# The first keys, the constants and the first loads of a two-layer attention kernel in another order

**Trace summary.** The page is one execution under the profiler, slowest core; times in us unless marked ns, Lnnn a source line. Parts: engine busy times, 40 slices in busy tenths (PEclk is TensorE's granted clock), DMA queues, the critical chain, the costliest instruction groups (busy, mean ns, idle before and its releaser), DMA issues. The chain is left out here.

```text
span 1388.3 us, 22400 instructions
## 1 busy us (share of the span) xinstructions
PE 1296.0 (93%) x7670; PEld 625.3 (45%) x7670; DVE 846.7 (61%) x1601; ACT 787.5 (57%) x1490; POOL 592.6 (43%) x707
## 2 busy tenths in 40 slices
PE   3799999999999999999999999999999999999998
PEld 1322335444454544445444444323233233888887
DVE  3887866465565655655565565678778784344442
ACT  1277675555545555555555555576767778444443
POOL 6454453635436454454534543334433203543440
PEclk8699999999999999999999999999999999999999
DMA  5454542322413224232141321435435331000000
GB/s 153 95 130 134 136 121 62 88 48 84 101 55 89 44 74 102 64 89 50 63 100 47 90 59 53 100 105 146 125 89 123 107 83 56 26 30 16 31 16 31
DMA packets 107251, 111.62 MB, mean 80 GB/s; under 512 B 19840, under 2 KB 86144, under 8 KB 107136
## 3 DMA queue, kind: packets, MB, share of 16 engines
q1 hardware_dynamic: 95872, 93.11, 26.9%
q10 hardware_dynamic: 11264, 17.05, 3.6%
HBM read 63.21 MB, written 46.66 MB: 79 GB/s over the span
## 5 line engine op out<-in xcount | busy, mean ns | idle before, releaser
L841 DVE TENSOR_REDUCE nmax<-ps 128x1 bf16<-128x512 f32 x1024 | 652.7, 687 | 388.0 <-PE ps L508 386.4
L721 ACT ACTIVATE probs<-ps 128x512 f32<-128x512 f32 x1024 | 551.5, 597 | 430.6 <-PE ps L523 428.9
L537 PE MATMUL ps_o<-probs,v_sb 128*32 128x512 f32 x2048 | 272.9, 604 | 10.1 <-ACT oraw L754 6.4
L640 PE MATMUL ps<-w,hT 128*128 128x256 f32 x1536 | 244.7, 293 | 15.1 <-DVE x_sb L894 6.7
L640 PEld LDWEIGHTS ps<-w,hT 128*128 128x128 f32 x1536 | 201.3, 188 | 94.0 <-issue 71.7
L508 PE MATMUL ps<-stack 48*128 48x512 f16 x1024 | 216.6, 384 | 21.7 <-DMA stack<-img 16.4
L622 PE MATMUL ps<-xnTf,w 128*128 128x512 f32 x768 | 207.9, 406 | 4.5 <-ACT probs L721 3.4
L523 PE MATMUL ps<-stack 49*128 49x512 f16 x1024 | 203.5, 386 | 4.6 <-ACT probs L721 3.8
L523 PEld LDWEIGHTS ps<-stack 49*128 49x128 f16 x1024 | 49.8, 93 | 315.7 <-issue 168.4
L622 PEld LDWEIGHTS ps<-xnTf,w 128*128 128x128 f32 x768 | 134.7, 188 | 50.8 <-issue 17.7
L773 ACT ACTIVATE h<-ps,b 128x512 f32<-128x512 f32 x128 | 88.3, 690 | 97.3 <-PE ps L622 77.0
(11 more groups left out here) (81 smaller groups left out, 1074.5 us busy)
## 6 DMA issues: line engine op xcount, KB each, us to landing
img<-qhl SPq DMA_DIRECT2D x192, 128.0 KB
stack<-img SPq DMA_DIRECT2D x64, 384.0 KB, 5.9
oscr<-oraw ACTq DMA_DIRECT2D x64, 256.0 KB, 3.9
cT<-in_ctx SPq DMA_DIRECT2D x16, 512.0 KB, 3.7
rbc<-rscr SPq DMA_DIRECT2D x32, 256.0 KB
num<-oscr SPq DMA_DIRECT2D x32, 256.0 KB
x_sb<-in_x SPq DMA_DIRECT2D x8, 512.0 KB, 4.7
wraw<-in_L_ffn_w SPq DMA_DIRECT2D x32, 128.0 KB, 3.6
```

Source lines behind the costliest of these rows:

```text
L537: last = pe.matmul(ps_o[32 * j:32 * (j + 1), :], v_sb[:, r % 2, kt * H + (g % TB) * G + j, :], probs[:, n % 3, j, :], start=(kt == 0), sto ...
L640: last = pe.matmul(ps_y[:, tt // 2, tt % 2, :], hT[:, c % 2, a, tt * P:(tt + 1) * P], w2[:, b, c, :], start=(c == 0 and m == 0 and tt % 2 ...
L721: act.activation(probs[:, e % 3, j, :], ps[:, BANK["e", g, kt, j], :], ACT.Exp, scale=1.0 / DH**0.5).then_inc(kdrained, 1)
L841: dve.tensor_reduce(nmax[:, g % 2, c:c + 1], ps[:, BANK["s", g, qt, pair, a], :], AX_X, ALU.max).then_inc(qdrained, 1)
```

**Timings so far.**

| What | us |
|---|---|
| median of 3 runs (lowest to highest) | 1390.05 (1389.8 to 1390.79) |
| the profiled execution's own time | 1390.4 |
| its span in the profile | 1388.3 |
| TensorE busy, share of the span | 1296.0, 93% |
| VectorE busy | 846.7, 61% |
| ScalarE busy | 787.5, 57% |
| GpSimd busy | 592.6, 43% |
| first statistics start, first normalisation (GpSimd) starts | 4.79, 6.80 |
| GpSimd's idle time ahead of the first normalisation | 4.57 |
| last operation of the mask work (kept_all) starts, lasts | 21.27, 0.14 |
| memsets of spread and penT; each of the two selects of spread | 0.95 each; 1.04 each |
| last half of the first keys (1.15 us) starts | 26.15 |
| second load of the stack is issued | 45.03 |

**Task.**

```python
def attention(q, k, v, mask):                 # one layer; H = 16 heads of 16
    qh, kh, vh = heads(q @ wq.T + bq), heads(k @ wk.T + bk), heads(v @ wv.T + bv)
    scores = einsum('bhqd,bhkd->bhqk', qh, kh) / sqrt(16)
    scores = where(mask == 0, -1e9, scores)   # the first layer alone; one mask for all
    return merge(einsum('bhqk,bhkd->bhqd', softmax(scores), vh)) @ wo.T + bo

def ffn(x):                                   # first layer
    top = top_k(softmax(x @ router_w.T + router_b), 4)     # 4 of 16 blocks of 64 hidden columns
    return (relu(x @ w1.T + b1) * blocks(top)) @ w2.T + b2

x = x + attention(layernorm(x), ctx, ctx, mask)
x = x + ffn(layernorm(x))
x = x + attention(layernorm(x), ctx, ctx, None)
x = x + gelu_ffn(layernorm(x))
```

**Change tried.**

- The first half of the first run's keys is projected in slot 4 of step STATS, ahead of the tokens' transposes, on TensorE, ScalarE and GpSimd; its halves come first in the order of `parts` (`place_of`), and are stored and loaded ahead of the queries'.
- GpSimd sets the key rows of `stack` (to a constant), `spread` and `penT` ahead of the tokens; the memset of `v_sb` is cut in two halves, one at TURN and one at step 0, and the first addition of the output bias moves to step 0.
- The first queries' `parts` wait for `rowany` (the third operation of the mask work) instead of all nine.
- The first load of `stack` is in three: all keys' slots, the first two query slots, the other two query slots, with a semaphore `stk_first` for the first two. Each is one transfer for either half of the partitions.
- ScalarE issues the loads of wk, the first context and the four q/k biases, which SyncE issued before, and then runs one small Exp. wq and wk have a semaphore each.
- TensorE does the step TURN and the first query projection ahead of its wait for `rowany`.

```diff
+    def project_at(t, s):
+        if (t, s) == FIRST_KEYS:
+            return 0, 0, 1
+        for m in range(2):
+            r = at_step(t, PROJ + m)
+            if r is not None and s in (0, 4) and (r, m, s) != (0, 0, 4):
+                return r, m, s // 4
+        return None
+    def place_of(n, kind):
+        return 1 - kind if n == 0 else kind
...
     V_SLOTS, O_SLOTS = (2, 6), (6, 2)
+    FIRST_KEYS = (STATS, 4)
...
-        G_IDENT, G_ONES, G_ROWS, G_ALL, V_SETUP = 5, 7, 9, 13, 9
+        G_IDENT, G_ONES, G_ROWS, G_ALL, G_VALUES, V_SETUP, V_ROWANY = 5, 7, 8, 12, 14, 9, 3
...
             def rows_out(n, kind):
                 m = n % 2
-                sp.wait_ge(qlo, 2 * n + kind + 1)
+                sp.wait_ge(qlo, 2 * n + place_of(n, kind) + 1)
...
                 dst = stack_at(n, 0)
+                if n == 0:
+                    for h0, arrived in ((0, stk_first), (2, stk[0])):
+                        for a in range(2):
+                            sp.dma_start(stack[64 * a:64 * a + QROWS, h0:h0 + 2, :],
+                                         img[0, 0].rearrange("(t a) r c -> a r t c", a=2)[a][:, h0:h0 + 2, :]).then_inc(arrived, 16)
+                    return
                 for a in range(2):
                     sp.dma_start(stack[64 * a:64 * a + QROWS, dst:dst + 8, :],
                                  img[n % 2].rearrange("k (t a) r c -> a r (k t) c", a=2)[a]).then_inc(stk[n % 2], 16)
+            def first_keys_in():
+                sp.wait_ge(img_w, 48)
+                for a in range(2):
+                    sp.dma_start(stack[64 * a:64 * a + QROWS, 4:8, :],
+                                 img[0, 1].rearrange("(t a) r c -> a r t c", a=2)[a]).then_inc(stk_first, 16)
...
             load_x(0)
             sp.dma_start(mraw, ins["maskT"].rearrange("(k p) q -> p k q", p=P)).then_inc(m_in, 16)
-            load_wqk(0)
-            load_c(0)
-            for l in range(2):
-                sp.dma_start(bqk[:, l, 0:4:2], ins["bq"][l].rearrange("(m p) -> p m", p=P),
-                             allow_slow_non_contiguous=True).then_inc(bqk_in, 16)
-                sp.dma_start(bqk[:, l, 1:4:2], ins["bk"][l].rearrange("(m p) -> p m", p=P),
-                             allow_slow_non_contiguous=True).then_inc(bqk_in, 16)
+            load_wq(0)
             load_bo(0)
...
+                        if (r, m) == (0, 0):
+                            rows_out(0, 1)
+                            first_keys_in()
                         rows_out(2 * r + m, 0)
...
-                if qt == 0 and pair == 0 and g % 2 == 0:
+                if qt == 0 and pair == 0 and g == 0:
+                    pe.wait_ge(stk_first, 64)
+                if qt == 0 and pair == 0 and (g == 1 or g % 2 == 0 and g > 0):
                     pe.wait_ge(stk[(g // 2) % 2], 32 * (g // 4 + 1))
...
-            for t in range(T_FIRST, PROJ):
+            for t in range(T_FIRST, TURN):
                 step(t, False)
             pe.wait_ge(setup_v, 1)
             pe.wait_ge(setup_g, G_ONES)
             for kt in range(TB):
                 last = pe.matmul(ps_o[:, :], onesb, keep[:, kt, :], start=(kt == 0), stop=(kt == TB - 1))
             last.then_inc(setup_p, 1)
-            pe.wait_ge(setup_v, 3)
+            for t in range(TURN, PROJ + 1):
+                step(t, False)
+            pe.wait_ge(setup_v, V_ROWANY)
             pe.matmul(ps_o[:, 0:1], onesf, kept[:, :], start=True, stop=True).then_inc(setup_p, 1)
-            for t in range(PROJ, 0):
+            for t in range(PROJ + 1, 0):
                 step(t, False)
             pe.wait_ge(setup_v, V_SETUP)
-            pe.wait_ge(setup_g, G_ROWS)
...
+            act.dma_start(wk[:, :, :], ins["wk"][0].rearrange("(k p) c -> p k c", p=P)).then_inc(wk_in, 16)
+            act.dma_start(cT[:, :, :], ctxT[:, :, 0:S]).then_inc(c_in, 16)
+            for l in range(2):
+                act.dma_start(bqk[:, l, 0:4:2], ins["bq"][l].rearrange("(m p) -> p m", p=P),
+                              allow_slow_non_contiguous=True).then_inc(bqk_in, 16)
+                act.dma_start(bqk[:, l, 1:4:2], ins["bk"][l].rearrange("(m p) -> p m", p=P),
+                              allow_slow_non_contiguous=True).then_inc(bqk_in, 16)
+            act.wait_ge(setup_g, 1)
+            act.activation(warm[:, :], half[:, :], ACT.Exp).then_inc(warmed, 1)
...
-                    dve.wait_ge(setup_g, G_ROWS)
+                    dve.wait_ge(setup_g, G_VALUES - 1 + min(r, 1))
...
             def constants_second():
+                width = FF // NB
                 k_rows = stack[:, :, :].bitcast(F32).rearrange("p (a k t) c -> p a k (t c)", k=2, t=4)[:, :, 1, :]
                 pool.memset(k_rows, MAX_SCALE_TWICE).then_inc(setup_g, 1)
-                pool.memset(v_sb[:, :, :, :].rearrange("p a h w -> p (a h w)"), 1.0).then_inc(setup_g, 1)
-                pool.wait_ge(setup_g, G_ROWS)
-            def constants_third():
                 pool.memset(spread[:, :], 1.0).then_inc(setup_g, 1)
                 pool.memset(penT[:, :, :].rearrange("p a s -> p (a s)"), 0.0).then_inc(setup_g, 1)
-                pool.wait_ge(setup_g, G_ONES + 4)
-                width = FF // NB
+                pool.wait_ge(setup_g, G_ROWS + 1)
                 pool.affine_select(out=spread[:, :], in_=spread[:, :], compare_op=ALU.is_ge, fill=0.0,
                                    base=0, pattern=[[1, FF]], channel_multiplier=-width).then_inc(setup_g, 1)
-                pool.wait_ge(setup_g, G_ONES + 5)
+            def constants_third():
+                width = FF // NB
+                pool.wait_ge(setup_g, G_ROWS + 3)
                 pool.affine_select(out=spread[:, :], in_=spread[:, :], compare_op=ALU.is_ge, fill=0.0,
                                    base=width - 1, pattern=[[-1, FF]], channel_multiplier=width).then_inc(setup_g, 1)
+            def value_ones(half_):
+                pool.memset(v_sb[:, half_, :, :].rearrange("p h w -> p (h w)"), 1.0).then_inc(setup_g, 1)
...
             def parts(r, m, kind):
-                u, n = 4 * r + 2 * m + kind, 2 * r + m
+                u, n = 4 * r + 2 * m + place_of(2 * r + m, kind), 2 * r + m
                 pool.wait_ge(kdrained, KD["p", r, m, kind] + 1)
                 if r < B and kind == 0:
-                    if u == 0:
-                        pool.wait_ge(setup_v, V_SETUP)
+                    if n == 0:
+                        pool.wait_ge(setup_v, V_ROWANY)
...
             constants_first()
+            constants_second()
             for t in range(T_FIRST, T_LAST + 1):
                 for s in range(8):
                     if 8 * t + s - 1 in F_AT and F_AT[8 * t + s - 1][0] < B:
                         hidden_halves(*F_AT[8 * t + s - 1])
-                    for m in range(2):
-                        r = at_step(t, PROJ + m)
-                        if r is not None and s in (1, 5):
-                            parts(r, m, s // 4)
+                    u = 8 * t + s - 1
+                    if project_at(u // 8, u % 8) is not None:
+                        parts(*project_at(u // 8, u % 8))
                     r = at_step(t, STATS)
                     if r is not None and s == TB:
                         normalise("a", r)
-                    if t == STATS and s == TB:
-                        constants_second()
-                    if t == 1 and s == TB:
+                    if t == TURN and s == 0:
                         constants_third()
+                        value_ones(0)
+                    if t == 0 and s == 0:
+                        value_ones(1)
+                        add_bias("a", 0)
                     r = at_step(t, TURN)
-                    if r is not None and s == TB:
+                    if r is not None and r > 0 and s == TB:
```

More of the change, by code:

```diff
@@ L151, in slot_turns @@
             yield ("x", r, s // 4), "act", 0
-        for m in range(2):
-            r = at_step(t, PROJ + m)
-            if r is not None and s in (0, 4):
-                yield ("p", r, m, s // 4), "act", 1
+        if project_at(t, s) is not None:
+            yield ("p", *project_at(t, s)), "act", 1
         r = ffn_at(t, F_TURN, -1)
@@ L252, in merged @@
         half = sb("half", [P, TB], F32)
+        warm = sb("warm", [P, TB], F32)
         q32 = sb("q32", [P, S], F32)
@@ L296, in merged @@
         ps_y = ps[:, RING:RING_WIDE, :].rearrange("p r (t d) -> p r t d", t=2)
-        wqk_in, wv_in, wo_in, bqk_in = sem("wqk_in"), sem("wv_in"), sem("wo_in"), sem("bqk_in")
+        wq_in, wk_in, wv_in, wo_in, bqk_in = sem("wq_in"), sem("wk_in"), sem("wv_in"), sem("wo_in"), sem("bqk_in")
         bv_in, bo_in, b2_in, b1_in, rw_in, m_in = sem("bv_in"), sem("bo_in"), sem("b2_in"), sem("b1_in"), sem("rw_in"), sem("m_in")
@@ L304, in merged @@
         rowd, qhi, qlo = sem("rowd"), sem("qhi"), sem("qlo")
-        img_w, stk = sem("img_w"), [sem("stk0"), sem("stk1")]
+        img_w, stk_first, stk = sem("img_w"), sem("stk_first"), [sem("stk0"), sem("stk1")]
```

(30 more changed lines are left out.)

**Estimate beforehand.** TensorE limits from about 60 us, so only the chain to the first scores counts: GpSimd done near 20.3 us, stores to 24.7, load 4, scores at 28.7; 9.7 gained less 0.2 gives 1380.5 us, between 1377.5 and 1384.5.

**After the run.** New time over old: 0.9954, so close to no change.

The changed kernel took 1384.64 us (median of 5 runs, 1382.06 to 1384.91) against 1390.05 us before (5 runs, 1389.8 to 1390.79): a ratio of 0.9954, 95% interval 0.994 to 0.9969, so 5.4 us less. I had forecast 1380.5 and a range up to 1384.5: the direction held, the median lies 0.14 us outside the range, and little more than half of the gain that I named was there. The profiled execution took 1383.14 us (span 1381.1), 7.26 us less than the one profiled before (1390.4).

A forecast was written before the change was run, and what follows sets the result against it.

The forecast's parts named there:

- What bounds the kernel, and that an earlier start carries through: TensorE limits from about 60 us; ahead of that, the chain to the first score matmul at 38.45 us sets the gain.
- the wait for the whole mask work holds GpSimd: Before, GpSimd waits until 21.41 us for the mask work; after, the row mask is there before 17 us.
- When GpSimd would be done with the queries' halves: GpSimd's line: constants to 8.2 us, normalisation to 12.6, keys' halves 1.8, select and memset, queries 2.9; done near 20.3 us.
- the keys need no tokens and no mask: On GpSimd, the keys' halves (1.8 us) follow the normalisation, and their DRAM trip is hidden behind its further work.
- The load in three: First load of the stack, now a quarter of the bytes: 4 us estimated instead of 6.81.
- the forecast start of the first scores: First score matmul at about 28.7 us instead of 38.45, a gain of 9.7.
- what follows shifts whole: Everything behind the first scores moves with them; until 60.60 us VectorE is busy 20.30 of 22.20 us with the maxima.
- TensorE at the low clock, 0.58, does not limit: In the VectorE-busy stretch until 60.60 us, TensorE at clock 0.58 is not the limit.
- the slower side that I had priced at 1393.5 us: Low clock carried into the TensorE-bound stretch: 18.73 us becomes 31.6, 12.9 lost against 9.5 gained; slower given 0.03.
- the forecast gain (9.5): Gain for the whole kernel, beside 9.7 us at the first scores and 0.2 given back.
- my allowance of 0.2: 0.2 us given back for contention among the first loads.

**Why the prediction was right in its direction and too large in its size.**

**What bounds the kernel, and that an earlier start carries through: right.** The time fell by 5.4 us (1390.05 to 1384.64), and the main cause is the start of the first score matmuls, at 30.73 us instead of 38.45. Two parts of the change make most of that gain: the keys' halves no longer end 2.68 us behind the queries', and the load that the scores wait for takes 4.11 us less. The queries' halves end 1.24 us earlier, and the way into DRAM takes 0.31 us more. With the load of the stack put back to one load of all slots, the first scores started at 34.30 us and the kernel took 1387.5 us; with the first keys put back behind the queries, they started at 35.74 us and it took 1386.63 us. The two overlap: 3.57 and 5.01 us are together more than 7.72. GpSimd's earlier constants, ScalarE's share of the loads and its early Exp were not put back alone; what each of them adds to the 1.24 us is not shown.

**That the wait for the whole mask work holds GpSimd: so in the kernel before, no longer in the changed one.** I had the queries wait until 21.41 us before and released them by the row mask after. With the full wait put back into the changed kernel, the first scores started at 30.89 us against 30.73. The mask work itself ends at 19.60 us in the changed kernel, ahead of GpSimd's arrival at 20.32. It is the order that decides: where the first layer's biases were issued ahead of the mask, the mask work ended at 20.73 us and GpSimd began with the queries at 18.38, so there the full wait would hold it again.

One visible cause of the shorter mask work is that the operation on VectorE that forms `maskT` from `keep` is down from 3.28 us to 0.90. Before, GpSimd's memset of the values overlapped it:

```profile
13.80 3.51 POOL L986 MEMSET v_sb<- 128x4096 f32 x1
...
14.58 3.28 DVE L924 TENSOR_SCALAR maskT<-probs 128x2048 bf16<-128x2048 bf16 x1
```

It ended 0.55 us behind the memset, at 17.86 us. In two of the runs a value memset of 1.80 us lay beside it again, with the first keys put back behind the queries and with the biases ahead of the mask; there it took 1.97 and 2.17 us and ended 0.55 us behind the memset both times. With the full mask wait put back, where no memset lay beside it, it took 0.68 us. The Trainium skill, "SBUF — State Buffer", section "Who interferes with whom", says that VectorE in some modes and GpSimd hold one pair of ports in turn, for a whole instruction. This trace agrees: in the changed kernel the four normalising operations of GpSimd took 3.13 us while a VectorE operation of 1.25 us ran beside them, and 2.17 us in the kernel with the biases ahead of the mask, where the later mask had moved that operation to the end of them (11.36 us). The memsets were not put back alone, so what their place brings to the time by itself stays open.

**When GpSimd would be done with the queries' halves: the step that failed.** I added up GpSimd's operations to "near 20.3 us" (the terms as I named them make 20.2); measured was 23.38. I had taken the keys' halves to follow the normalisation at once, since "the keys need no tokens and no mask", and put at nothing what they do wait for: their projection and ScalarE's wait for the biases. The normalisation ended at 12.71 us, about where I had it (12.6). Its four operations took 3.13 us instead of 2.17, but the step ahead of them took 1.05 us instead of 1.59 and the constants were done 0.4 us earlier than I had them. Then GpSimd stood idle for 2.53 us.

Two things end late there. The context landed so that the keys' projection ran from 9.39 to 13.14 us. And ScalarE waited until 14.48 us for four small bias loads, which now stood behind the weights and the context on its queue while SyncE's queue moved tokens and mask; they took 8.6 to 10.5 us to land, where they had taken 6.4 to 6.9. The first keys need only the first layer's two, which were there by 12.3 us; the last to land was the key bias of the second layer, so the wait held for a load that the step did not use. From these times I estimate that the wait made 1.3 of the 2.53 us (ScalarE began at 14.49 us where the projection would have let it begin near 13.2) and the projection the rest. With the first layer's biases issued ahead of the mask and the second layer's awaited only in its own layer, which let the context land 1.5 us earlier too, GpSimd's idle time was 0.74 us and the queries' halves started at 18.38 us instead of 20.32. The shorter wait alone was not run. The slow projection of the keys, 3.75 us, wasn't it by itself: with TensorE kept busy by extra matmuls that projection took 1.95 us, the bias wait stayed, and the first scores started at 31.10 us. The remaining 0.55 us of the miss are longer operations, the keys' halves above all (2.17 us instead of 1.8), and the gaps between them.

The loads on two queues are a case of what the Trainium skill, "DMA: Bandwidth & Descriptors", section "Issuing engines are not separate DMA queues", states: transfers started by different engines run on the same 16 DMA engines and interleave. The trace agrees: with wk and the context moved to ScalarE's queue, the mask's load took 8.7 us to land instead of 6.3.

**The load in three: right, and mis-sized to the safe side.** I estimated 4 us for the first part of the load of the stack, a quarter of its bytes; it took 2.70 against 6.81 for the whole. The way of the queries' halves into DRAM took 4.65 us where my sum had 4.4 (20.3 to 24.7). So to 28.7 us, the forecast start of the first scores, GpSimd added 3.1 and the way into DRAM 0.25, and the load took 1.3 off: 30.73. The 1.3 us were luck, as nothing in the forecast gave them; without them the miss would have been larger.

**That what follows shifts whole: right up to the first exponential, not quite to the end.** The first exponential came 8.07 us earlier, the profiled execution ended 7.26 us earlier, and between 200 and 850 us some 0.5 us of the lead went, little by little. The traces of the six other runs lose between 0.1 and 0.7 us of theirs in the same stretch; the cause stays open. I had also held that TensorE at the low clock, 0.58, does not limit the stretch from the first scores to the first exponential. That is in doubt: with extra matmuls and a clock of 1.00 the stretch took 21.72 us instead of 22.87, though it varies from 22.35 to 23.30 us among the kernels at 0.57 to 0.59. The low clock did not stay: it was 0.99 where TensorE became the limit, and the slower side that I had priced at 1393.5 us did not come.

**What is left.** Of the 4.1 us between the forecast gain (9.5) and the median's (5.4), 2.0 are the start of the first scores, some 0.3 what went on the way to the end (7.72 to 7.26) beyond my allowance of 0.2, and 1.85 the medians against the profiled executions (1384.64 against 1383.14 after, 1390.05 against 1390.4 before). The last is scatter whose cause stays open: the five runs lie in two groups, 1382.06 and 1383.14 on one side, 1384.64 to 1384.91 on the other, and the kernel with the full wait for the mask work, whose first scores start 0.16 us apart, had a median of 1382.61; the nine runs of both together have 1383.14. Whether the low clock makes this scatter stays open: with extra matmuls, which in the profiled run raised the granted clock to 1.00 from 31 to 52 us, the runs still spread from 1381.5 to 1386.63 us, but the longest had the lowest mean clock (0.994 against 0.997 and 0.998), and where in that run the clock was low no trace of it shows.

**What to carry to other kernels.**

When work is moved ahead of what it used to wait for, list every operand of each step of it, small biases too, and what each wait covers, and see from the DMA view when each load lands under the new order of issue: here one wait covered four 1 KB loads behind 768 KB of weights and context, and the last to land, which ended a wait of GpSimd's of 2.53 us, belonged to the second layer. A load that one engine waits for is worth cutting to what the first instruction needs; here 2.70 us stood for 6.81. A wait that looks like the limit in the trace may be shadowed in the new order by the next one, so price it against the engine's own arrival.

**What the runs showed that I had not expected.**

In the changed kernel the first projection that TensorE runs takes twice as long as the next, and that made the order of two projections matter: with the keys ahead, theirs took 3.75 us and the queries' 1.96; with the queries first, theirs took 3.56 us on the chain; with extra matmuls ahead of both, the keys' took 1.95. In the kernel before, where the transposes and the mask's matmuls had kept TensorE at work from 10.34 us on, the first projection, at 14.96 us, took 1.96. That the slow ones ran at TensorE's lower clock is inferred, as the profile's clock records begin behind them; where a record shows the clock, it fits: with the extra matmuls it was 0.67 during the queries' projection, which took 2.80 us. The low clock may also cost time where VectorE is 92% busy: with it raised from 0.58 to 1.00 by extra matmuls, the stretch from the first scores to the first exponential went from 22.87 to 21.72 us, and the first value projection in it, behind which the scores for VectorE stand, from 3.78 to 2.18. The kernels left at the low clock differ among themselves by nearly as much (22.35 to 23.30 us), so the price is not settled.
